# The rope halves of the queries swapped by two SBUF-to-SBUF transfers in a fused FFN, attention, FFN layer

### Which function is being tuned?

```python
x = x + 0.5 * ffn(layernorm(x))
x = x + attn(layernorm(x))
x = x + 0.5 * ffn(layernorm(x))          # x is (4, 1024, 256) f32

def attn(h):                              # 16 heads, DQK 128, DPE 64, latent 64
    q = (h @ q_w.T).reshape(b, s, 16, 192)
    q_nope, q_pe = q[..., :128], q[..., 128:]
    kvc = h @ kv_down_w.T                 # 64 latent + 64 rope columns
    kv = (layernorm(kvc[..., :64]) * ln_g + ln_b) @ kv_up_w.T
    k_nope, v = split(kv)
    q_pe, k_pe = rope(q_pe), rope(kvc[..., 64:])
    probs = softmax(concat(q_nope, q_pe) @ concat(k_nope, k_pe).T / sqrt(192))
    return (probs @ v) @ out_w.T

def rope(x):                              # the halves of 32 change places
    x1, x2 = split(x)
    return concat([x1 * cos - x2 * sin, x2 * cos + x1 * sin])
```

### What was edited?

ScalarE copies all 128 rows of the projected queries from PSUM into `q_sb`. SyncE then moves the two halves of 32 rope rows from `q_sb` into `rotated` with places exchanged, by two transfers of 64 KB. VectorE makes one product of 64 partitions from PSUM with the cos table and one of 64 partitions in place on `rotated` with the sin table, whose signs are arranged for the new order; before, it made one of 64 and two of 32 partitions, all read from PSUM. VectorE's products wait for both transfers.

```diff
+        self.swap = sem("at_swap")
@@ SyncE, after the loads
+                def swap_halves(n):
+                    sp.wait_ge(at.qlat, n + 1)
+                    reach(sp, at.qtok, n)
+                    middle = LAT + HALF
+                    sp.dma_start(rotated[LAT:middle, :, :], q_sb[middle:P, :, :]).then_inc(at.swap, 16)
+                    sp.dma_start(rotated[middle:P, :, :], q_sb[LAT:middle, :, :]).then_inc(at.swap, 16)
+
+                swap_halves(0)
                 sp.wait_ge(kv.rope, 2)
                 sp.wait_ge(ld.cs, 16)
                 sp.dma_start(cs[:, :, :, :], rope_in[:, CT:, :, :]).then_inc(ld.cs, 16)
+                swap_halves(1)
+                swap_halves(2)
...
                 for n in range(NG):
                     sp.wait_ge(at.qlo, n + 1)
                     maxima_rows(n)
+                    if n and n + 2 < NG:
+                        swap_halves(n + 2)
@@ ScalarE, latent_queries(n)
-                    nc.scalar.activation(q_sb[0:LAT, :, :], query_bank(n)[0:LAT, :].rearrange("p (h q) -> p h q", h=2), ACT.Copy
+                    nc.scalar.activation(q_sb[:, :, :], query_bank(n).rearrange("p (h q) -> p h q", h=2), ACT.Copy
                                          ).then_inc(at.qlat, 1)
@@ VectorE, rotate(n)
-                    dve.wait_ge(at.qp, n + 1)
-                    dve.wait_ge(at.qlat, n + 1)
+                    dve.wait_ge(at.swap, 32 * (n + 1))
                     dve.wait_ge(ld.qcs, 16 * (n // PAIRS + 1))
-                    reach(dve, at.qhi, n)
-                    reach(dve, at.qtok, n)
-                    middle = LAT + HALF
-                    for out, to, here, table in ((q_sb, slice(LAT, P), slice(LAT, P), 0),
-                                                 (rotated, slice(LAT, middle), slice(middle, P), 1),
-                                                 (rotated, slice(middle, P), slice(LAT, middle), 1)):
-                        rows_ = here.stop - here.start
-                        ins = nc.vector.tensor_tensor(out[to, :, :], query_bank(n)[here, :].rearrange("p (h q) -> p h q", h=2),
-                                                      qcs[here, table, :].unsqueeze(1).to_broadcast([rows_, 2, HC]), ALU.mult)
+                    here = query_bank(n)[LAT:P, :].rearrange("p (h q) -> p h q", h=2)
+                    for out, side, table in ((q_sb, here, 0), (rotated, rotated[LAT:P, :, :], 1)):
+                        ins = nc.vector.tensor_tensor(out[LAT:P, :, :], side,
+                                                      qcs[LAT:P, table, :].unsqueeze(1).to_broadcast([DPE, 2, HC]), ALU.mult)
                     ins.then_inc(at.rope, 1)
@@ the tables
-        turned = np.stack([np.concatenate([own[0], own[0]]), np.concatenate([own[1], -own[1]])], axis=1)
+        turned = np.stack([np.concatenate([own[0], own[0]]), np.concatenate([-own[1], own[1]])], axis=1)
```

### What did one profiled run look like?

The page is one execution under the profiler, slowest core; times in us unless marked ns, Lnnn a source line. Parts: engine busy times, 40 slices in busy tenths (PEclk is TensorE's granted clock), DMA queues, the critical chain, the costliest instruction groups (busy, mean ns, idle before and its releaser), DMA issues.

```text
span 359.8 us, 5703 instructions; the slowest of 8 cores (355.0 to 359.8 us)
## 1 busy us (share of the span) xinstructions
PE 337.3 (94%) x1860; PEld 255.6 (71%) x1860; DVE 272.4 (76%) x439; ACT 233.8 (65%) x423; POOL 207.6 (58%) x192
## 2 busy tenths in 40 slices
PE   6589796999799999999999999999999999999997
PEld 5567785889457667676776776766767677667986
DVE  3298977767987697977978878779788797755632
ACT  1547613242568886978768878787687878875432
POOL 2326524565647965765757649657587477443513
PEclk9699998999969999999999999999999999999999
DMA  6999100000000000000000000000000000000000
GB/s 112 316 324 333 43 0 0 17 0 3 1 0 2 0 0 3 0 0 2 15 4 0 0 2 1 1 2 0 2 0 2 2 0 0 2 1 2 0 31 30
DMA packets 5340, 11.30 MB, mean 31 GB/s; under 512 B 640, under 2 KB 4288, under 8 KB 4672
## 3 DMA queue, kind: packets, MB, share of 16 engines
q1 hardware_dynamic: 4608, 10.36, 9.0%
q10 hardware_dynamic: 704, 0.60, 1.2%
HBM read 10.36 MB, written 0.52 MB: 30 GB/s over the span
## 4 chain that ended last, share of the span: by engine, by line
PE 57%; DVE 21%; issue 10%; ACT 6%; DMA 2%; SPq 2%; POOL 1%; DVEq 0%; ACTq 0%; POOLq 0%
PE s_pair L1564 13%; PE pair L1583 6%; PE pair L1491 6%; DVE mx L1309 5%; DVE p_lo L829 4%; PE pre_bank L1514 4%; PE pair L1587 4%; PE pair L575 3%; DVE rotated L1239 3%; PE bank L591 3%; PE s_pair L664 2%; PE pre_bank L664 2%; PE pre_bank L575 2%; DMA kvu<-in_kvu 2%; DVE q_sb L1239 2%
## 5 line engine op out<-in xcount | busy, mean ns | idle before, releaser
L829 POOL TENSOR_TENSOR p_lo<-prob,p_hi 128x512 f16<-128x512 f32 x92 | 128.3, 1406 | 38.1 <-ACT p_hi L1075 36.7
L1063 ACT ACTIVATE prob<-s_pair,raise_p 128x512 f32<-128x512 f32 x128 | 88.0, 688 | 36.0 <-PE s_pair L1564 33.0
L1309 DVE TENSOR_REDUCE mx<-pre_bank 128x1 f32<-128x1024 f32 x58 | 70.5, 1215 | 7.3 <-PE pre_bank L1514 6.7
L1075 ACT ACTIVATE p_hi<-prob 128x512 fp32r<-128x512 f32 x120 | 75.1, 626 | 0.0
L1564 PE MATMUL s_pair<-q_hi,kst_lo 128*128 128x512 f32 x128 | 54.1, 423 | 0.1
L1564 PE MATMUL s_pair<-q_lo,kst_hi 128*128 128x512 f32 x128 | 50.6, 396 | 0.0
L1564 PE MATMUL s_pair<-q_hi,kst_hi 128*128 128x512 f32 x128 | 50.3, 393 | 0.0
L923 POOL TENSOR_TENSOR q_sb<-q_sb,rotated 64x512 f32<-64x512 f32 x16 | 20.5, 1283 | 41.6 <-DVE rotated L1239 38.1
L1583 PE MATMUL pair<-p_hi,vst 128*128 128x512 f32 x128 | 40.6, 399 | 2.0 <-DVE p_lo L829 1.6
L1514 PE MATMUL pre_bank<-kst_hi,q_hi 128*128 128x512 f32 x116 | 37.0, 401 | 0.2 <-DVE mx L1309 0.2
L829 DVE TENSOR_TENSOR p_lo<-prob,p_hi 128x512 f16<-128x512 f32 x36 | 33.0, 916 | 1.2 <-ACT p_hi L1075 0.5
(11 more groups left out here) (239 smaller groups left out, 766.0 us busy)
## 6 DMA issues: line engine op xcount, KB each, us to landing
qn_raw<-in_qn SPq DMA_DIRECT2D x2, 1024.0 KB, 13.7
ow_raw<-in_ow SPq DMA_DIRECT2D x1, 2048.0 KB, 15.5
kvu<-in_kvu SPq DMA_DIRECT2D x1, 1024.0 KB, 11.2
qp_raw<-in_qp SPq DMA_DIRECT2D x1, 1024.0 KB, 12.6
dn_raw<-in_dn SPq DMA_DIRECT2D x1, 640.0 KB, 16.3
gu_raw<-in_gu SPq DMA_DIRECT2D x2, 256.0 KB, 9.8
gu_raw<-in_gu SPq DMA_DIRECT2D x1, 512.0 KB, 11.1
x<-in_x SPq DMA_DIRECT2D x1, 512.0 KB, 15.5
```

What stands on the lines that cost most here:

```text
L829: vec.tensor_tensor(p_lo[:, kt % SPLIT_BUFS, :], prob[:, kt % PROB_BUFS, :], f32(p_hi[:, kt % SPLIT_BUFS, :]), ALU.subtract).then_inc(done, 1)
L1063: nc.scalar.activation(prob[:, kt % PROB_BUFS, :], S_BANK[kt % 2], ACT.Exp, bias=raise_p[:, :], scale=SCALE).then_inc(at.e, 1)
L1075: nc.scalar.activation(p_hi[:, kt % SPLIT_BUFS, :], prob[:, kt % PROB_BUFS, :], ACT.Copy).then_inc(at.phi, 1)
L1309: nc.vector.reduce_max(mx[n % 2][:, b:b + 1], maxima_bank(n, b), AX).then_inc(at.mx, 1)
```

### What were the times without the change?

| | before |
|---|---|
| median of 3 runs | 362.73 us (362.52 to 364.71) |
| profiled execution, span of its slowest core | 359.8 us |
| spans of the 8 cores | 355.0 to 359.8 us |
| mean granted TensorE clock of the cores | 0.976 to 0.989 |
| busy: PE, DVE, ACT, POOL | 94%, 76%, 65%, 58% |

### What happened to the run time?

The edit cost 6.2% of the run time.

| | before | changed |
|---|---|---|
| median | 363.12 us (4 runs) | 386.07 us (384.96 to 386.50, 4 runs) |
| ratio | | 1.0618, 95% interval 1.0581 to 1.0655: slower by 23 us |
| span of the slowest core in the profiled execution | 359.8 us | 384.4 us |
| busy: PE, DVE, ACT, POOL | 94%, 76%, 65%, 58% | 91%, 66%, 61%, 55% |

A forecast was written before the change was run, and what follows sets the result against it. TensorE was taken to bound the head-pair loop, with VectorE level. From 362.7 us, 20 us for thirteen loop rotations and 2 us for rotations 0 and 1 gave 385 us, range 374 to 394.

The forecast's parts named there:

- GpSimd's stop: GpSimd's addition in the loop comes later; given no cost, as GpSimd idles 38 us ahead of it.
- The wait's length: VectorE's products in each pair start 0.1 + 0.57 + 1.9 = 2.6 us after ScalarE's copy, 2.5 us later than before.
- The delay for each rotation: In the loop, VectorE 1.8 us later per pair; thirteen rotations give 23 us, less 3 us of slack: 20 us.
- The saving buys nothing in the loop: TensorE bounds the head-pair loop with VectorE level; one VectorE product of 0.69 us a pair goes.
- The traffic: Load of the two 64 KB transfers per rotation on other engines; the forecast's sum has no term for it.
- Rotations 0 and 1: Ahead of the loop, they stall the second half of the first FFN by about 2 us together.
- The wait that ends last: In the loop, TensorE waits for VectorE's low probabilities, which come 1.8 us later in each pair.

### Why was the prediction right?

The forecast was 385 us, and 386.07 us was measured. The main cause of the 23 us is that VectorE's products now wait until two transfers have landed, and that two engines which take their work in order, VectorE and GpSimd, stand still behind this wait with the next row maximum and the next low probabilities in their queues. With VectorE's products moved behind that work, and GpSimd's addition behind one tile of low probabilities, and the transfers kept, the kernel took 369.6 us, 16.5 us less than the changed kernel. The sum came out right in part by luck, as one of its terms, GpSimd's stop, was put at nothing for a wrong reason.

- **The wait's length** (forecast: the first product 2.6 us after ScalarE's copy, from 0.1 + 0.57 us of issue and an estimated 1.9 us to land). It was 2.67 us at the median of the loop's rotations (2.65 to 3.12), and the 32 transfers of 64 KB took 2.0 us from issue to landing at the median. The Trainium skill's page "DMA: Bandwidth & Descriptors", section "Anatomy of one DMA", gives about 2.0 us of fixed cost and bytes over 436 GB/s for a DMA issued from GpSimd. That makes an estimate of 2.15 us for 64 KB; here SyncE issued them, and the trace has 2.0 us.
- **The delay for each rotation** (forecast: 2.5 us later, 0.69 us less to do, 1.8 us, less 0.25 us of slack: 1.55 us, thirteen times). The products ended 3.96 us after the copy at the median, and 2.20 us before the change: 1.76 us. From the first to the last copy of the context, which twelve rotations lie between, the time grew by 17 to 18 us, 1.4 to 1.5 us each. On the slowest core an estimated 2 us of the whole are a lower TensorE clock after two early stops; a core where it stayed at 1.00 still lost 17.1 us in the loop.
- **The saving buys nothing in the loop** (forecast: TensorE bounds the loop). With the two products, no transfers and no exchange of the halves the kernel took 361.7 us, and its loop 208.2 us, as before. Behind the wait a product does count: with the old three products behind such transfers the kernel took 408.9 us, 21 to 23 us more than the changed kernel, part of it by a slower TensorE clock.
- **The traffic** was left out of the sum, and rightly: with the same 32 transfers and nobody waiting for them the kernel took 363.4 us, as before.
- **Rotations 0 and 1** (forecast: 2 us together; rotation 2 had no term). From ScalarE's first copy of queries to the first context copy the cores took 4 to 6 us more, in which rotations 0 to 3 lie; with about 1.5 us for rotation 3 this is 2 to 4 us for the other three, at or above the forecast. A further 1.2 us on the slowest core lie ahead of that first copy, where nothing is changed; the cores of one execution differ there by more (63.1 to 67.6 us before).
- **The step that missed: GpSimd.** The forecast said that its later addition would not matter since GpSimd idles 38 us ahead of it. That idle time was no slack: it is GpSimd standing in its order with low probabilities behind the addition that were ready or soon ready. It grew to 67 us. With both engines' order as in the changed kernel the time was 386.1 us; with VectorE's stop removed and GpSimd's left, the kernel still took 382.6 us; with GpSimd's removed and VectorE's left, 389.2 us; only with both removed 369.6 us. The sum came out right all the same because the two stops overlap in time, so that VectorE's delay alone was already about what the loop loses.
- **The wait that ends last was partly another one.** The forecast had TensorE wait for VectorE's low probabilities. TensorE waited for the row maxima that VectorE makes right behind the products: 11.4 us ahead of those matmuls, since they write one pair of banks that VectorE must first have read, and 0.4 us for low probabilities. These did hold ScalarE, which waited 14.4 us in 13 waits for the buffer that they free. As both follow VectorE's products, the delay passed on was about the same.

The page "DMA: Bandwidth & Descriptors" of the Trainium skill, section "Rules for kernel authors", says to issue a DMA early, do compute, and wait on its semaphore late. The trace agrees for the order of work: the same transfers with the waits placed later cost 6 us, not 23 us. With both moves the loop still takes 4.5 us more than before: half of it lies in the one step in which VectorE also applies a layernorm, and no run shows the cause of the rest.

### What carries over to other kernels?

A transfer between two engines' work costs its latency in every queue that stands behind it, not once: follow the wait from engine to engine and ask at each what ready work lies behind it in the order. Idle time ahead of an instruction of an in-order engine is slack only if nothing that is ready, and that another engine needs, stands behind that instruction. To hide such a transfer, move each waiting instruction behind ready work in all these queues at once; here a move in VectorE's queue alone gained 3.5 us, one in GpSimd's alone lost 3 us, and both together gained 16.5 us.

### What did the runs show of the hardware beyond that?

- TensorE's clock can fall after a stop of less than 2 us. With VectorE's three products behind the transfers, TensorE was busy 0.24 us of the 2 us ahead of 232 us; the clock was then granted at 0.70 and 0.50 (the 1.2 GHz level) in the next two stretches of 2 us, and a matmul of 512 columns took 0.63 us, not 0.39 us. Other stops, of 1.5 to 1.7 us, in the same trace left it at 1.00. In the changed kernel a stop of 1.5 us ahead of 138 us was followed by 0.76 and 0.50 in two stretches of 2 us, and with stops of at most 1.1 us it stayed at 1.00 from 160 to 290 us.
- VectorE's subtraction of two SBUF tiles (`q_lo`, 128x512) took 1.68 us at the median before the change and 0.68 us after it, with the same instruction and GpSimd at work on SBUF in both. In the step before the change VectorE's instruction (205.34 to 207.01 us) ended 0.54 us after a GpSimd one that ran at its start (to 206.47 us). With both moves VectorE's second product (205.83 us, 1.05 us, not 0.68) ended 0.55 us after the GpSimd one that ran at its start (204.59 to 206.33 us). The Trainium skill's page "SBUF — State Buffer", section "SBUF: two separate sides", says that of a VectorE instruction with two SBUF inputs and a GpSimd one that reads SBUF the first to start holds a shared pair of ports for its whole length, and the other waits. These times fit that, but no run here was made to show it.
